# One-hot inputs spread by TensorE into PSUM, and a ninth looked-up table, in a recommendation tower

**Trace summary.** The page is one execution under the profiler, slowest core; times in us unless marked ns, Lnnn a source line. Parts: engine busy times, 40 slices in busy tenths (PEclk is TensorE's granted clock), DMA queues, the critical chain, the costliest instruction groups (busy, mean ns, idle before and its releaser), DMA issues.

```text
span 122.7 us, 2459 instructions
## 1 busy us (share of the span) xinstructions
PE 95.8 (78%) x960; PEld 81.3 (66%) x960; DVE 52.1 (42%) x101; ACT 47.7 (39%) x69; POOL 80.5 (66%) x81
## 2 busy tenths in 40 slices
PE   5937799999989984935551749829996957999992
PEld 5926578888868864924441639719984946789891
DVE  2039899999999912522040014105033114211121
ACT  4154899898995522332100300410331321312212
POOL 2779888988897878787777778787877774023000
PEclk9999999999999999997568555996799999999999
DMA  2689999999999522138321247322247422053100
GB/s 34 228 255 240 248 238 257 253 257 241 235 279 237 155 80 69 48 79 154 101 66 43 68 88 142 99 64 51 64 82 134 112 56 60 5 87 57 36 0 1
DMA packets 19696, 15.35 MB, mean 125 GB/s; under 512 B 13957, under 2 KB 15873, under 8 KB 19685
## 3 DMA queue, kind: packets, MB, share of 16 engines
q1 hardware_dynamic: 14898, 10.09, 35.1%
q0 software_dynamic: 2416, 4.82, 15.7%
q10 hardware_dynamic: 2370, 0.29, 1.6%
HBM read 13.70 MB, written 1.49 MB: 124 GB/s over the span
## 4 chain that ended last, share of the span: by engine, by line
POOL 62%; issue 17%; PE 13%; DMA 4%; POOLq 2%; DVE 1%; ACT 1%; SPq 0%
POOL mixed_sb L344 54%; POOL side_sb L336 7%; PE banks L489 4%; PE banks L496 4%; DMA mixed_sb<-in_mixed_table,mixed_rows_sb 2%; PE banks L483 2%; POOLq L348 2%; DMA side_ids_sb<-in_side_ids 2%; PE banks L503 1%; PE banks L451 1%; PE banks L430 1%; DVE hidden L616 1%; SPq L364 0%; ACT hidden L670 0%; ACT y_sb L609 0%
## 5 line engine op out<-in xcount | busy, mean ns | idle before, releaser
L344 POOL DMA_INDIRECT mixed_sb<-in_mixed_table,mixed_rows_sb x64 | 68.8, 1074 | 19.5 <-issue 19.5
L626 DVE TENSOR_SCALAR one_hot<-lookup_ids_sb,starts_sb 125x512 fp32r<-125x512 int32 x60 | 25.6, 491 | 5.9 <-DMA lookup_ids_sb<-in_lookup_ids 5.7
L430 PE MATMUL banks<-identity,mixed_sb 128*128 128x128 f32 x64 | 11.9, 313 | 19.3 <-DMA mixed_sb<-in_mixed_table,mixed_rows_sb 19.2
L413 PE MATMUL banks<-one_hot,high 125*128 125x512 f32 x60 | 24.1, 402 | 3.6 <-DVE low L640 2.8
L415 PE MATMUL banks<-one_hot,low 125*128 125x512 f32 x60 | 23.5, 391 | 0.0
L430 PEld LDWEIGHTS banks<-identity,mixed_sb 128*128 128x128 f32 x64 | 7.9, 155 | 22.6 <-DMA mixed_sb<-in_mixed_table,mixed_rows_sb 22.0
L451 PE MATMUL banks<-turned 128*56 128x52 f32 x512 | 18.3, 233 | 0.0
L451 PEld LDWEIGHTS banks<-turned 128*56 128x56 f32 x512 | 16.5, 148 | 2.5 <-issue 2.0
L577 DVE COPY turned<-banks 128x512 f32<-128x512 f32 (+1 forms) x7 | 4.4, 634 | 27.2 <-PE banks L430 27.2
L413 PEld LDWEIGHTS banks<-one_hot,high 125*128 125x128 f32 x60 | 11.3, 188 | 7.0 <-issue 4.5
L577 ACT COPY turned<-banks 128x512 f32<-128x512 f32 (+1 forms) x10 | 6.2, 616 | 23.2 <-PE banks L430 23.2
(11 more groups left out here) (32 smaller groups left out, 74.6 us busy)
## 6 DMA issues: line engine op xcount, KB each, us to landing
raw<-in_tbl SPq DMA_DIRECT2D x6, 448.0 KB
lookup_ids_sb<-in_lookup_ids SPq DMA_DIRECT2D x8, 256.0 KB, 7.4
raw<-in_tbl SPq DMA_DIRECT2D x2, 560.0 KB
products_dram<-products SPq DMA_DIRECT2D x12, 91.0 KB
mixed_sb<-in_mixed_table,mixed_rows_sb POOLq DMA_INDIRECT x64, 7.3
pairs<-products_dram SPq DMA_DIRECT2D x16, 39.0 KB
w_sb<-in_w SPq DMA_DIRECT2D x2, 256.0 KB
w_sb<-in_w SPq DMA_DIRECT2D x1, 512.0 KB, 15.9
```

The lines of the kernel that those rows point to most:

```text
L344: pool.indirect_dma_start(mixed_sb[:, n, :], None, mixed_table, bass.IndirectOffsetOnAxis(ap=mixed_rows_sb[:, n:n + 1], axis=0),).then_inc ...
L413: pe.matmul(lookup_ps[:, i % 2, :], high[0:TABLE_PARTS, i % 2, c, :], columns, start=(c == 0), stop=False)
L430: last = pe.transpose(turn_ps[:, n % 2, k, :], source, identity[:])
L626: dve.tensor_scalar(one_hot[0:TABLE_PARTS, n % ONE_HOT_RING, :], lookup_ids_sb[0:TABLE_PARTS, i % RAW_RING, :], float(-c), starts_sb[0:TAB ...
```

**Starting point.**

| | before |
|---|---|
| median of 3 runs | 123.95 us (123.61 to 126.53) |
| the profiled execution's own time | 124.74 us |
| its span | 122.7 us |
| TensorE busy | 95.8 us (78%) |
| VectorE busy | 52.1 us (42%) |
| ScalarE busy | 47.7 us (39%) |
| GpSimd busy | 80.5 us (66%) |
| mean granted TensorE clock | 0.917 |

**Task.**

```python
e = stack([tbl_f[ids[:, f]] for f in range(26)], axis=1)        # 512 samples, 128 numbers each
x = concatenate([r_bottom_output[:, None, :], e], axis=1)       # [512, 27, 128]
gram = einsum('bfd,bgd->bfg', x, x)
z = gram[:, TRIU_I, TRIU_J]                                     # 351 pairs of features
h = concatenate([z, r_bottom_output], axis=1)                   # [512, 479]
h = maximum(h @ W_top1 + b_top1, 0)                             # 512 wide
h = maximum(h @ W_top2 + b_top2, 0)                             # 256 wide
y = h @ W_top3
```

**Change tried.** One side table becomes a looked-up one, of 1,250 rows: nine tables are looked up, in 78 chunks, of which ScalarE makes two one-hots per table (18) and VectorE the other 60. Four indirect DMAs fall away. The ids no longer come by eight broadcasting DMAs of 256 KB: they are loaded once as nine rows, ScalarE converts them, and TensorE spreads them over 125 partitions with a selecting matmul, once for VectorE's bank and once for ScalarE's. Both engines read the ids from PSUM. The 16 opening matmuls on the identity become 8 and 4 around the first spreading, and VectorE clears some rows of four PSUM banks.

```diff
-SIDES = 2
+SIDES = 1
...
-SCALAR_CHUNKS_OF = [1] * len(LOOKUP)
+SCALAR_CHUNKS_OF = [2] * len(LOOKUP)
...
+WARM_UPS = (8, 4)
...
+UNUSED_ROWS = slice(32, 64)
...
+VECTOR_IDS_BANKS, SCALAR_IDS_BANKS = [2, 3], [4, 5]
+ID_COLUMNS = BATCH + len(LOOKUP) * TABLE_PARTS
...
-        lookup_ids_sb = sb("lookup_ids_sb", [P, RAW_RING, BATCH], I32)
+        ids_raw = sb("ids_raw", [len(LOOKUP), ID_COLUMNS], I32)
+        ids_rows = sb("ids_rows", [len(LOOKUP), ID_COLUMNS], F32R)
...
-            def load_lookup_ids(i):
-                sp.dma_start(lookup_ids_sb[:, i % RAW_RING, :], lookup_ids[i:i + 1, :].to_broadcast([P, BATCH])
-                             ).then_inc(lookup_ids_in[i], 16)
...
             for i in range(RAW_RING, len(LOOKUP)):
 
                 sp.wait_ge(high_set, i - RAW_RING + 1)
                 sp.wait_ge(low_set, i - RAW_RING + 1)
                 load_table(i)
-                sp.wait_ge(one_hot_set, FIRST_VECTOR[i - RAW_RING + 1])
-                sp.wait_ge(distance_set, FIRST_SCALAR[i - RAW_RING + 1])
-                load_lookup_ids(i)
...
+            def spread_ids(i):
+
+                for bank in (VECTOR_IDS_BANKS[i % 2], SCALAR_IDS_BANKS[i % 2]):
+                    last = pe.matmul(banks[0:TABLE_PARTS, bank, :],
+                                     ids_rows[:, BATCH + i * TABLE_PARTS:BATCH + (i + 1) * TABLE_PARTS],
+                                     ids_rows[:, 0:BATCH], start=True, stop=True)
+                last.then_inc(ids_spread, 1)
+
             def lookup(i):
+                if 1 <= i < len(LOOKUP) - 1:
+                    spread_ids(i + 1)
                 pe.wait_ge(high_set, i + 1)
                 pe.wait_ge(low_set, i + 1)
...
             pe.wait_ge(identity_set, 1)
-            for bank in PRODUCT_BANKS:
-                for k in range(BANK // P):
-                    pe.matmul(banks[:, bank, k * P:(k + 1) * P], identity[:], identity[:], start=True, stop=True)
+            for _ in range(WARM_UPS[0]):
+                pe.matmul(turn_ps[:, 0, 0, :], identity[:], identity[:], start=True, stop=True)
+            pe.wait_ge(ids_rounded, 1)
+            pe.wait_ge(banks_cleared, 1)
+            spread_ids(0)
+            spread_ids(1)
+            for _ in range(WARM_UPS[1]):
+                pe.matmul(turn_ps[:, 0, 0, :], identity[:], identity[:], start=True, stop=True)
...
                 dve.tensor_scalar(one_hot[0:TABLE_PARTS, n % ONE_HOT_RING, :],
-                                  lookup_ids_sb[0:TABLE_PARTS, i % RAW_RING, :],
+                                  banks[0:TABLE_PARTS, VECTOR_IDS_BANKS[i % 2], :],
                                   float(-c), starts_sb[0:TABLE_PARTS, kind:kind + 1],
                                   ALU.add, ALU.is_equal).then_inc(one_hot_set, 1)
 
             def make_one_hots(i):
-                dve.wait_ge(lookup_ids_in[i], 16)
+                dve.wait_ge(ids_spread, i + 1)
                 make_one_hot(i, 0)
...
+            dve.memset(banks[UNUSED_ROWS, PRODUCT_BANKS[0]:PRODUCT_BANKS[-1] + 1, :], 0.0
+                       ).then_inc(banks_cleared, 1)
...
-                act.wait_ge(lookup_ids_in[i], 16)
+                act.wait_ge(ids_spread, i + 1)
...
-                    act.activation(distance[0:TABLE_PARTS, :], lookup_ids_sb[0:TABLE_PARTS, i % RAW_RING, :],
+                    act.activation(distance[0:TABLE_PARTS, :], banks[0:TABLE_PARTS, SCALAR_IDS_BANKS[i % 2], :],
...
             act.dma_start(starts_sb[:], starts).then_inc(starts_in, 16)
+            act.dma_start(ids_raw[:], lookup_ids).then_inc(lookup_ids_in, 16)
+            act.wait_ge(lookup_ids_in, 16)
+            act.copy(ids_rows[:], ids_raw[:]).then_inc(ids_rounded, 1)
             round_table(0)
```

More of the change, by code:

```diff
@@ L271, in dlrm_tower @@
         starts_in, mixed_ids_in, side_ids_in = sem("starts_in"), sem("mixed_ids_in"), sem("side_ids_in")
-        lookup_ids_in = [sem(f"lookup_ids_in_{i}") for i in range(len(LOOKUP))]
+        lookup_ids_in, ids_rounded, ids_spread = sem("lookup_ids_in"), sem("ids_rounded"), sem("ids_spread")
         table_in = [sem(f"table_in_{i}") for i in range(len(LOOKUP))]
         dense_in, dense_spread, w1_in, w2_in, small_in = sem("dense_in"), sem("dense_spread"), sem("w1_in"), sem("w2_in"), sem("small_in")
+        banks_cleared = sem("banks_cleared")
         ones_set, identity_set, padding_set = sem("ones_set"), sem("identity_set"), sem("padding_set")
@@ L366, in _ @@
             load_table(0)
-            load_lookup_ids(0)
             sp.dma_start(dense_turned[:], dense).then_inc(dense_in, 16)
@@ L755 @@
     side_ids = ids[:, SIDE].reshape(TILES, P, SIDES).transpose(1, 0, 2).reshape(P, TILES * SIDES)
+    chosen = np.eye(len(LOOKUP), dtype=ids.dtype).repeat(TABLE_PARTS, axis=1)
+    lookup_ids = np.concatenate([ids[:, LOOKUP].T, chosen], axis=1)
     starts = np.zeros((P, FIRST_START + FIRST_SCALAR[-1]), np.float32)
@@ L770 @@
         arg("side_ids", side_ids), [arg(f"tbl_{f}", tables[f]) for f in SIDE],
-        arg("lookup_ids", ids[:, LOOKUP].T), [arg(f"tbl_{f}", tables[f]) for f in LOOKUP],
+        arg("lookup_ids", lookup_ids), [arg(f"tbl_{f}", tables[f]) for f in LOOKUP],
         arg("mixed_ids", mixed_ids), arg("mixed_table", np.concatenate([tables[f] for f in MIXED])),
```

**After the run.** New time over old: 0.946, so faster.

| | before | after |
|---|---|---|
| median | 124.53 us (4 runs, 123.61 to 126.53) | 118.03 us (4 runs, 116.63 to 118.57) |
| the profiled execution's own time | 124.74 us | 116.63 us |
| its span | 122.7 us | 114.0 us |
| TensorE busy | 95.8 us (78%) | 105.9 us (93%) |
| VectorE busy | 52.1 us (42%) | 69.7 us (61%) |

The ratio of after to before is 0.946, with a 95% interval of 0.935 to 0.957: faster. Some executions of every kernel here are one to two per cent slower than its fastest, so ratios and their intervals compare the faster ones alone, and of the profiled executions only that of the table moved alone (119.75 us) is a slower one.

A forecast was written before the change was run, and what follows sets the result against it. The prediction took GpSimd to bound the kernel, its gathers being 62% of the chain that ended last. It summed 124 - 5 - 1, so 118.3 us with a little lost at the end, range 115.8 to 122.0 us.

The forecast's parts named there:

- Four side gathers fewer are 5 us: GpSimd's chain: three late gathers at 0.94 + 0.30 us, one or two in the lookups; 5 us or a little more.
- One-hots from PSUM gain 1 us on balance in the gathers: Gathers in the lookups: VectorE's PSUM reads stretch them less, 0.24 us for each of about ten; about 1 us on balance.
- the split of the ninth table: Gathers in the lookups: a ninth VectorE split may stretch one more gather by 1.1 us.
- The lookups end near 53 us, at ScalarE's pace: Lookups: one more ScalarE one-hot per table and one more table, so they end near 53 us instead of 45.
- 12 us more for ScalarE: Lookups: one more ScalarE one-hot per table, 0.72 + 0.63 us, nine times 1.35 us or 12 us.
- TensorE catches up before the last gather: After the lookups: TensorE, which waits much for gathers, catches up before the last one, keeping longer lookups off the chain.
- The rival named in the prediction: Pair products: longer ScalarE lookups leave TensorE a backlog at the last gather, giving back 5 us: 124.5 us; no separate chance.
- A steadier clock: TensorE after the lookups: expected to catch up with a steadier clock; no size given.

The follow-up runs named there:

- the ids' path alone: The kernel after with two side tables and eight looked-up ones again, keeping two ScalarE one-hots per table: 118.0 us, ratio 0.952.

**Why the prediction was right in its time and wrong in three of its steps.**

The time, 118.03 us for a predicted 118.3, came out of two misses that cancel, so that the closeness is luck. The main cause of the outcome is GpSimd's row of gathers: its last instruction ends at 91.08 instead of 103.02 us, 11.9 us earlier, where 6 us had been forecast. Against it stands a backlog of TensorE that had been forecast as next to nothing and gave back 3.1 us in the profiled execution, and 4.5 us in a second one. "Stretch" below is what the whole row of gathers takes above 0.945 us of instruction and 0.305 us of issue each; a "split" is VectorE's subtraction `low` for one table; a "turn" is TensorE's transposition of gathered rows, which is the first work to need them.

- **Four side gathers fewer are 5 us: right.** With the table moved alone, and the ids still broadcast into SBUF, the last gather ended 5.0 us earlier and the kernel took 118.4 us for 124.2.
- **One-hots from PSUM gain 1 us on balance in the gathers: the right sign, and the term that was mis-sized.** The stretch of the gathers fell from 9.9 to 2.2 us. That it is VectorE's source, int32 ids in SBUF before and f32 ids in PSUM after, and not the broadcasts' traffic that fell away with it, is shown by two runs: with only VectorE's reads put back to SBUF the stretch was 8.3 us and the last gather ended at 97.16 us; with the broadcasts alone put back, unread, it was 2.6 us and 91.42 us. The sum had a gain of 0.24 us for each of about ten gathers beside one-hots, and a loss of 1.1 us for the split of the ninth table, as if a split cost a gather a constant. It is no such constant. A gather that begins in a split ends later by about what is left of the split, and after the change 0.2 to 0.55 us were left each time, where before five of eight such gathers had 1.1 us or more left. The share of these gathers fell from 6.6 to 1.9 us, a gain of 4.7 us where a loss had been counted; the share of all others fell from 3.3 to 0.3 us, near the 2.4 us counted. Why gathers fall so early in a split when one-hots read SBUF was not tested by itself; that these gathers held 6.6 to 7.2 us of stretch in all three such kernels, and 1.3 to 2.7 us in the five with PSUM, is what the traces show.
- **The lookups end near 53 us, at ScalarE's pace: wrong in the engine and in the size.** They ended at 59.1 us, and VectorE was the one without a gap, 48.96 us busy of the 49 us from 8 to 57 us, against 41.32 us for ScalarE. The prediction had priced VectorE's one-hots as before. A one-hot took 491 ns in the mean from SBUF and 747 ns from PSUM, and at its pace, 0.41 against 0.67 us, sixty of them are 16 us more. Nor do the 53 us follow from the prediction's own terms: 12 us more for ScalarE on top of 45, and a table more, are over 57. ScalarE's pace does set the end near there where VectorE keeps its own: with the table moved alone the lookups ended at 54.3 us, ScalarE 44.40 us busy of the same 49 and VectorE 37.56. With VectorE reading SBUF in the otherwise changed kernel they ended at 55.9 us, and VectorE waited 7.6 us for TensorE to use up one of its ring of four one-hots; TensorE takes them behind the previous table's products with ScalarE's one-hots and the spreading of the ids.
- **TensorE catches up before the last gather: wrong, the step that failed behind that one.** From the end of the lookups TensorE had 35.5 us of work and waits ahead of the turn of the block before the last (59.06 to 94.51), and the gathers would have let it begin 3.1 us sooner. The rival named in the prediction, longer lookups that leave a backlog, was thus at work, at 3 to 5 us, and did not turn the sign only because the gathers had gained twice what was counted. With the last looked-up table cut to 500 rows (four chunks instead of ten), and the gathers as they were, the lookups ended at 54.0 us, TensorE waited for gathers again, and the kernel took 113.4 us for 117.7. For the same reason the two halves of the change do not add: the table alone and the ids' path alone each gave about 6 us (118.4 and 118.0 us for 124.2), both gave 6.5.
- **A steadier clock: right.** The mean granted clock rose from 0.917 to 0.985. Before, TensorE waited 18.8 us for gathers after the lookups, and from 68 to 75 us, with such waits ahead of it, it was granted 0.50, the lower of its two levels (1.2 of 2.4 GHz); after, it waited for none, and was granted 1.00 in the same 7 us, the upper one. How much of the time the clock gave back was not parted from the rest.

The Trainium skill bears on the mis-sized terms in two places. "VectorE: DVE Perf Modes", section "Why PSUM operands drop a tier", says that the two-port mode needs both SBUF read ports and that an operand in PSUM caps float32 at the single rate; the trace agrees in direction, with 0.41 and 0.67 us from one-hot to one-hot for 512 columns, a factor of 1.6. "SBUF — State Buffer", section "Who interferes with whom", says that VectorE in a two-port mode contends with GpSimd, that with at most one SBUF input outside these modes it does not, and that with two SBUF inputs it contends with a GpSimd instruction that reads SBUF. The rows agree with all three: most gathers beside one-hots take 1.15 to 1.3 us with SBUF reads and 0.95 us with PSUM reads, and a gather begun in a split, which has two SBUF inputs, waits for its end.

**What to carry to other kernels.**

An engine that shares a resource with the bottleneck should be judged by what it costs the bottleneck, not by its own pace: VectorE's one-hots became 60% slower from one to the next, and the row of gathers lost 7.7 us of stretch. When the engine at the end of the chain is given several microseconds, work out from the same rows when the next engine would be done (here the end of the lookups plus TensorE's 35 us), since two gains that each are real alone may both run into it. And what a wait costs beside another instruction depends on where in it the waiter begins, so price it by the time left, not by the count.

**What the runs showed that was not expected.**

- The gathers and the tables can fall into step. Before, in the middle of the lookups, two gathers and their stretches filled 3.91 us (2.03 + 0.30 + 1.28 + 0.30), which is the 3.9 us from one table's split to the next (17.17, 21.13, 25.05 us), so that three tables in a row a gather began about 0.1 us into the split. After, four gathers of 1.25 us and 0.09 us of stretch fill the 5.09 us from split to split, and one begins 0.21 us before a split's end, for four tables in a row. That this is what sets the time left is read from the rows; no run moved the phase alone, and the other two kernels with SBUF reads kept no such step.
- DMA engines at 0.94 instead of 0.61 busy did not lengthen the gathers' instructions.
- The granted clock fell just behind TensorE's wait of 3 us for the first part's pairs, and not by the same amount: in the stretch from 75 to 85 us it was 0.83 in the profiled execution of after and 0.68 in the second one. Of the two stretches, after first:

```profile
75.00:85.00 10.00, 10.00 (x144) 9.33 (x143) 2.28 (x4) 3.32 (x6) 7.57 (x8) 0.83 0.51 108
```

```profile
75.00:85.00 10.00, 9.66 (x108) 8.89 (x109) 2.29 (x4) 1.90 (x4) 7.56 (x9) 0.68 0.52 109
```

  TensorE began 144 and 108 matmuls in them. The second execution was 0.8 us behind the first when that wait ended (75.34 for 74.51 us) and 2.1 us behind at the turn of the block before the last (96.57 for 94.51). So this stretch holds a part of the difference between the two, whose spans are 114.0 and 116.1 us, now that TensorE's work and not the gathers sets the end. What the wait itself costs was not tried: it stood in the kernel with the short table too (3.3 us) and was made up for there.
